# Pairwise field products: both halves' sums in one block, two product rings, another order of jobs

**Profiler page.** The page is one execution under the profiler, slowest core; times in us unless marked ns, Lnnn a source line. Parts: engine busy times, 40 slices in busy tenths (PEclk is TensorE's granted clock), DMA queues, the critical chain, the costliest instruction groups (busy, mean ns, idle before and its releaser), DMA issues.

```text
span 615.8 us, 7393 instructions
## 1 busy us (share of the span) xinstructions
PE 592.3 (96%) x3136; PEld 194.7 (32%) x3136; DVE 573.9 (93%) x496; ACT 11.4 (2%) x18; POOL 510.2 (83%) x124
## 2 busy tenths in 40 slices
PE   3999999999999999999999999999999999999997
PEld 1323333333333333333323323332333323333331
DVE  3889999999999989999989989998989989898995
ACT  0000000000000000000000000000000000000000
POOL 0468999999999959999959959995959959595992
PEclk9899999999999999999999999999999999999999
DMA  8999310010500100023050003205004041040000
GB/s 292 406 407 405 129 34 12 15 35 7 169 19 11 37 15 30 10 71 113 10 159 29 31 15 84 95 15 166 14 31 153 27 127 57 22 133 18 1 17 18
DMA packets 22864, 52.90 MB, mean 86 GB/s; under 512 B 2224, under 2 KB 10928, under 8 KB 22832
## 3 DMA queue, kind: packets, MB, share of 16 engines
q1 hardware_dynamic: 20384, 47.98, 22.9%
q10 hardware_dynamic: 2448, 4.46, 1.9%
HBM read 47.97 MB, written 4.46 MB: 85 GB/s over the span
## 4 chain that ended last, share of the span: by engine, by line
DVE 81%; POOL 8%; PE 6%; issue 2%; DMA 1%; POOLq 1%; SPq 0%; ACT 0%; DVEq 0%
DVE prod L320 81%; POOL prod L225 8%; PE tps L236 4%; PE rps L283 3%; DMA xs<-x_t 1%; POOLq L94 1%; SPq L137 0%; SPq L133 0%; ACT sums L198 0%; DVEq L319 0%
## 5 line engine op out<-in xcount | busy, mean ns | idle before, releaser
L225 POOL TENSOR_TENSOR prod<-prod 128x2048 f32<-128x2048 f32 x112 | 509.2, 4546 | 92.9 <-DVE prod L320 84.5
L320 DVE TENSOR_TENSOR prod<-tps,mult 128x1024 f32<-128x1024 f32 x464 | 536.2, 1217 | 23.7 <-PE tps L236 20.3
L236 PE MATMUL tps<-xs,weights 64*128 64x512 f32 x1920 | 450.1, 607 | 9.7 <-DMA xs<-x_t 5.5
L236 PEld LDWEIGHTS tps<-xs,weights 64*128 64x128 f32 x1920 | 169.0, 187 | 291.2 <-issue 206.1
L283 PE MATMUL rps<-prod,ones_quad 128*32 128x512 f32 x896 | 119.3, 604 | 10.7 <-POOL prod L225 10.7
L320 DVE TENSOR_TENSOR prod<-tps,xs 128x1024 f32<-128x1024 f32 x32 | 37.8, 1220 | 13.9 <-DMA xs<-x_t 7.7
L283 PEld LDWEIGHTS rps<-prod,ones_quad 128*32 128x32 f32 x896 | 17.6, 107 | 96.7 <-issue 72.9
L283 PE MATMUL rps<-prod,ones_pair 128*32 128x512 f32 x192 | 25.2, 604 | 0.0
L198 ACT ACTIVATE sums<-rps 128x512 f32<-128x512 f32 x17 | 10.1, 597 | 601.2 <-PE rps L283 601.2
L244 PE MATMUL tps<-xs,weights 64*64 64x512 f32 x128 | 15.6, 602 | 0.0
L283 PEld LDWEIGHTS rps<-prod,ones_pair 128*32 128x32 f32 x192 | 3.9, 108 | 18.0 <-DVE prod L320 14.4
## 6 DMA issues: line engine op xcount, KB each, us to landing
mult<-x_multipliers SPq DMA_DIRECT2D x22, 1024.0 KB, 9.1
xs<-x_t SPq DMA_DIRECT2D x32, 512.0 KB, 14.5
weights<-w_t SPq DMA_DIRECT2D x56, 128.0 KB, 2.1
sums_t<-sums ACTq DMA_DIRECT2D x17, 256.0 KB, 2.0
weights<-w_t SPq DMA_DIRECT2D x12, 64.0 KB, 1.7
```

What stands on the lines that cost most here:

```text
L225: nc.gpsimd.tensor_tensor(v[:, 0], v[:, 0], v[:, 1], ALU.add).then_inc(added, 1)
L236: last = nc.tensor.matmul(tps[:, buf, row, :], weights[E * row:E * row + E, slot, 128 * h:128 * h + 128], x_part(row, k, b, c), start=True ...
L320: nc.vector.tensor_tensor(prod[:, m % PBUF, h, c], tps[:, i % TBUF], multiplier(job, h, b, c), ALU.mult).then_inc(prod_ready, 1)
```

**Starting point.**

| what | value |
|---|---|
| time, median of 3 runs | 619.26 us (617.68 to 619.65) |
| profiled execution | 617.74 us, span 615.8 us |
| TensorE busy | 592.3 us (96%) |
| VectorE busy | 573.9 us (93%), 496 products |
| GpSimd busy | 510.2 us (83%), 112 adds |
| granted TensorE clock | 0.997 of full speed |

**Task.**

```python
row, col = np.triu_indices(32, k=1)
p = x[:, row]                       # x: [2048, 32, 64]
q = x[:, col]
out = jnp.einsum('bni,oni,bno->bn', p, kernel, q)   # kernel: [64, 496, 64]
```

**Change tried.** The ones-matmuls of both halves of job n - 1 stand in one block behind the T of both halves of job n. `prod` is split: `prod0` with a ring of four halves for the first products and the sums, `prod1` with a ring of three for the second products of quad jobs. TensorE waits for the add that frees a place of `prod1` before it makes the T that fills it; VectorE no longer waits for sums. Waits for x and multipliers are made once instead of each time. The chunks of a quad half come in the order of the first products, then the second. The jobs without adds stand in other places, and the multipliers follow their order. The constructor is given a DMA scratch of 4096.

```diff
-PBUF = 3
+H0BUF = 4
+H1BUF = 3
-SUM_LAG = 2
+SCRATCH = 4096
-JOBS = ([("pair", 7)] + quads(7, 0, 2) + [("diag", 0)] + quads(7, 2, 14)
-        + quads(6, 0, 6) + [("pair", 6)] + quads(6, 6, 12)
-        + quads(5, 0, 4) + [("diag", 1)] + quads(5, 4, 8) + [("pair", 5)] + quads(5, 8, 10)
-        + quads(4, 0, 4) + [("diag", 2)] + quads(4, 4, 6) + [("pair", 4)] + quads(4, 6, 8)
-        + quads(3, 0, 3) + [("diag", 3)] + quads(3, 3, 5) + [("pair", 3)] + quads(3, 5, 6)
-        + quads(2, 0, 2) + [("pair", 2)] + quads(2, 2, 4)
-        + quads(1, 0, 2) + [("pair", 1), ("pair", 0)])
+JOBS = ([("pair", 7)] + quads(7, 0, 2) + [("diag", 0)] + quads(7, 2, 8) + [("pair", 6)] + quads(7, 8, 14)
+        + [("pair", 5)] + quads(6, 0, 6) + [("pair", 4)] + quads(6, 6, 12)
+        + [("diag", 1)] + quads(5, 0, 6) + [("pair", 3)] + quads(5, 6, 10) + [("diag", 2)] + quads(4, 0, 6)
+        + [("pair", 2)] + quads(4, 6, 8) + quads(3, 0, 4) + [("diag", 3)] + quads(3, 4, 6) + quads(2, 0, 4)
+        + [("pair", 1)] + quads(1, 0, 2) + [("pair", 0)])
-QUAD_CHUNKS = [(0, 0), (1, 0), (0, 1), (1, 1)]
+QUAD_CHUNKS = [(0, 0), (0, 1), (1, 0), (1, 1)]
-        prod = sb("prod", [128, PBUF, 2, 2, 2, CH])
+        prod0 = sb("prod0", [128, H0BUF, 2, 2, CH])
+        prod1 = sb("prod1", [128, H1BUF, 2, 2, CH])
...
-                    v = prod[:, p].rearrange("p h c a n -> p h (c a n)")
-                    nc.gpsimd.tensor_tensor(v[:, 0], v[:, 0], v[:, 1], ALU.add).then_inc(added, 1)
+                    into = prod0[:, m % H0BUF].rearrange("p c a n -> p (c a n)")
+                    other = prod1[:, quads_before(m) % H1BUF].rearrange("p c a n -> p (c a n)")
+                    nc.gpsimd.tensor_tensor(into, into, other, ALU.add).then_inc(added, 1)
...
+                    if (h, c) == (1, 0) and quads_before(m) >= H1BUF:
+                        pe.wait_ge(added, quads_before(m) - H1BUF + 1)
...
-            for m in range(len(HALVES)):
-                half(m)
-                if m >= SUM_LAG:
-                    sum_half(m - SUM_LAG)
-            for m in range(len(HALVES) - SUM_LAG, len(HALVES)):
-                sum_half(m)
+            for n in range(NJ):
+                half(2 * n)
+                half(2 * n + 1)
+                if n >= 1:
+                    sum_half(2 * n - 2)
+                    sum_half(2 * n - 1)
+            sum_half(2 * NJ - 2)
+            sum_half(2 * NJ - 1)
...
-                if m >= PBUF:
-                    dve.wait_ge(half_summed, m - PBUF + 1)
                 for i, (h, c) in enumerate(chunks_of(job), chunks_before(m)):
                     dve.wait_ge(t_ready, i + 1)
-                    nc.vector.tensor_tensor(prod[:, m % PBUF, h, c], tps[:, i % TBUF], multiplier(job, h, b, c),
+                    into = prod1[:, quads_before(m) % H1BUF, c] if h else prod0[:, m % H0BUF, c]
+                    nc.vector.tensor_tensor(into, tps[:, i % TBUF], multiplier(job, h, b, c),
                                             ALU.mult).then_inc(prod_ready, 1)
```

More of the change, by code:

```diff
@@ L43 @@
 BANKS = len(HALVES) // PLACES
-QUAD_CHUNKS = [(0, 0), (1, 0), (0, 1), (1, 1)]
+QUAD_CHUNKS = [(0, 0), (0, 1), (1, 0), (1, 1)]
 PLAIN_CHUNKS = [(0, 0), (0, 1)]
-MULTIPLIERS = [("quad", 7, 0), ("diag", 0, 1), ("quad", 6, 1), ("quad", 5, 0), ("diag", 1, 1), ("quad", 4, 1),
-               ("diag", 2, 0), ("quad", 3, 0), ("diag", 3, 1), ("quad", 2, 1), ("quad", 1, 0)]
+MULTIPLIERS = [("quad", 7, 0), ("diag", 0, 1), ("quad", 6, 1), ("diag", 1, 0), ("quad", 5, 1), ("diag", 2, 0),
+               ("quad", 4, 1), ("quad", 3, 0), ("diag", 3, 1), ("quad", 2, 1), ("quad", 1, 0)]
 def chunks_of(job):
@@ L220, in _ @@
                 if JOBS[n][0] == "quad":
-                    p = m % PBUF
                     pool.wait_ge(prod_ready, chunks_before(m) + 4)
-                    v = prod[:, p].rearrange("p h c a n -> p h (c a n)")
-                    nc.gpsimd.tensor_tensor(v[:, 0], v[:, 0], v[:, 1], ALU.add).then_inc(added, 1)
+                    into = prod0[:, m % H0BUF].rearrange("p c a n -> p (c a n)")
+                    other = prod1[:, quads_before(m) % H1BUF].rearrange("p c a n -> p (c a n)")
+                    nc.gpsimd.tensor_tensor(into, into, other, ALU.add).then_inc(added, 1)
         @block.tensor
@@ L255, in half @@
                 for k in movers:
-                    pe.wait_ge(x_loaded[k][b], 16)
+                    if (k, b) not in seen:
+                        seen.add((k, b))
+                        pe.wait_ge(x_loaded[k][b], 16)
                 for i, (h, c) in enumerate(chunks_of(job), chunks_before(m)):
@@ L284, in sum_half @@
                                             ones[:, 28 - 4 * place:60 - 4 * place],
-                                            prod[:, m % PBUF, 0, q // 2, q % 2, :],
+                                            prod0[:, m % H0BUF, q // 2, q % 2, :],
                                             start=place == 0, stop=place == PLACES - 1)
                 last.then_inc(half_summed, 1)
-            for m in range(len(HALVES)):
-                half(m)
-                if m >= SUM_LAG:
-                    sum_half(m - SUM_LAG)
-            for m in range(len(HALVES) - SUM_LAG, len(HALVES)):
-                sum_half(m)
+            seen = set()
+            for n in range(NJ):
[6 more added lines that the diff above has]
+            sum_half(2 * NJ - 1)
         @block.vector
@@ L306, in multiplier @@
                 return mult[:, slot, :, part]
+            seen = set()
             for m, (n, b) in enumerate(HALVES):
                 job = JOBS[n]
[L310 to L314, removed]
-                if m >= PBUF:
-                    dve.wait_ge(half_summed, m - PBUF + 1)
+                if job[:2] + (b,) not in seen:
+                    seen.add(job[:2] + (b,))
+                    if job[0] == "pair":
+                        dve.wait_ge(x_loaded[2 * job[1] + 1][b], 16)
+                    else:
+                        i = multiplier_of(job)
+                        dve.wait_ge(mult_loaded[MULTIPLIERS[i][2]][b], 16 * nth_in_slot(i))
                 for i, (h, c) in enumerate(chunks_of(job), chunks_before(m)):
                     dve.wait_ge(t_ready, i + 1)
-                    nc.vector.tensor_tensor(prod[:, m % PBUF, h, c], tps[:, i % TBUF], multiplier(job, h, b, c),
+                    into = prod1[:, quads_before(m) % H1BUF, c] if h else prod0[:, m % H0BUF, c]
+                    nc.vector.tensor_tensor(into, tps[:, i % TBUF], multiplier(job, h, b, c),
                                             ALU.mult).then_inc(prod_ready, 1)
@@ L374 @@
     f32 = mybir.dt.float32
-    nc = bacc.Bacc("TRN2", target_bir_lowering=False, num_devices=1)
+    nc = bacc.Bacc("TRN2", target_bir_lowering=False, num_devices=1, dynamic_dma_scratch_size=SCRATCH)
     arrays = {"x_t": xt, "x_multipliers": xm, "w_t": w}
```

**After the run.** Slower: a run takes 4.5% more time than it did.

The changed kernel took 645.49 us (median; 645.25 to 646.97) against 619.38 us for the kernel before: ratio 1.0446, 95% interval 1.042 to 1.0472, so 26.1 us slower. The span of the profiled execution grew from 615.8 to 643.3 us, 27.5 us.

The account below looks back on a forecast made before the run. The prediction took the ring of three T buffers, joining TensorE and VectorE without slack, as the bound. 43 joints times 0.85 us added 37 us to the kernel before, giving 656 us, range 632 to 666.

Parts of the forecast that it names:

- where the wait comes: At the end of a quad job VectorE waits about 0.9 us; the place between the job's halves becomes free.
- 43 joints that count: Of 67 joints between jobs, some 20 beside jobs without adds and about four in the loading phase are left out.
- no slack: Between halves, the ring of three T buffers ties TensorE to VectorE's beat; 0.99 us of ones-matmuls just fits.
- what a joint costs: Between quad jobs: about 0.9 us of wait, 0.04 won back between halves; 0.85 each, 37 us over 43.
- VectorE's wait for sums: At VectorE's starts: dropping this wait gains nothing, since it wasn't the last to end.
- the jobs without adds keep their waits: Beside jobs without adds, VectorE's waits of 0.52 and 1.73 us stay unchanged, however the jobs are spread.
- The other side: The kernel gets faster, chance 0.16: second set hidden, ten waits of 2.25 us removed, ending near 598 us.
- The rival: Second set hides behind work counted as serial, ten 2.25 us waits go; near 598 us; faster had chance 0.16.

**Why the prediction was right, and too high by 11 us.**

**The cause.** The kernel became 26.1 us slower because the second set of ones-matmuls delays the first T of the next job. T, TensorE's product that VectorE multiplies, goes through three buffers, and the last T of a job can't start before VectorE has freed one; from there VectorE has only three products in hand, while TensorE has that T, the ones-matmuls and the next T to do one after the other. One set (0.99 us) fitted into this time, a block of two (1.85 us) doesn't. With the two sets put apart again, one behind each half of a job, and nothing else altered, the kernel took 618.74 us, against 645.49 with the block and 619.38 before the change. With half the columns in the second set the block was 0.42 us shorter, VectorE's wait at a joint (the place between two quad jobs) fell from 0.75 to 0.33 us, and the time to 622.28 us.

**Right: where the wait comes.** The prediction said that TensorE had no slack between one half and the next, that two sets at a joint would therefore make VectorE wait, that the waits would stand between jobs and not between the halves of one, at 43 joints that count, and that the loading phase would hide the first ones. The trace has a wait of 0.75 us between two quad jobs, none between halves; behind the first diag job there are 54 quad jobs in ten stretches, so 44 joints; and the first of them starts at 43.82 us, where it started at 43.86.

**Right, but not for the reason given: no slack.** The prediction had TensorE follow VectorE in the kernel before, the fourth T of a half waiting for the half's first product. Its weight load does wait for that product, but the matmuls don't come later for it. The four T that begin at 304.16 us start at 304.16, 305.12, 305.98 and 306.84, and the ones-matmuls come at once behind the fourth:

```profile
307.80 1.06 PE L283 MATMUL rps<-prod,ones_quad 128*32 128x512 f32 x8
```

The next T starts at 308.79. So TensorE takes 4.63 us for a half without waiting for VectorE, and VectorE, whose four products need 4 x 1.13 = 4.53, follows TensorE. TensorE makes a T in 0.86 to 0.96 us and VectorE uses one in 1.13. Over four T (3.64 us, from 304.16 to 307.80) TensorE gets ahead by about 0.9 us, nearly the 0.99 that one set takes. The three buffers bound that lead. In the changed kernel the first five T of a job start 0.86 to 0.96 us apart and the last three 1.13, as buffers come free: eight T don't give the lead for two sets.

**Too high: what a joint costs.** The prediction took 0.9 us of wait at the end of a job less 0.04 won between its halves, 0.85 net. Measured: a quad job went from 9.26 to 9.89 us, 0.63 more. Three sizes were off.
- The second set adds 0.86 us (the block takes 1.85, one set took 0.99), close to the 0.9.
- VectorE now starts 1.18 us after a job's first T starts, where 1.27 was read. The 1.27 was right for the kernel before, between quad halves too (304.16 to 305.44). There a wait instruction of its own, for T and for the sums, stood ahead of each half's products: it took 0.05 us, with 0.04 from its end to the product. In the changed kernel few are left, and none at the joints shown (rows below). So 0.10 us of the second set's 0.86 came back, which gives about the 0.75 of wait.
- A place between halves gives back 0.10, not 0.04. Eight products in one stretch take 9.14 us and one alone 1.22, so products follow each other every (9.14 - 1.22) / 7 = 1.13 us: each starts before the one ahead of it has ended. Where a set of ones-matmuls stood, a half took TensorE's 4.63 us instead of 4 x 1.13 = 4.53; the next product started only when the one before had ended. So a quad job lost 0.20 before (9.26 against 9.06), and loses 0.83 now (9.89), 0.63 more.

VectorE's wait instructions, the kernel before first (line, operation, times; shortest, median and longest in ns):

```profile
L319 DVEq EVENT_SEMAPHORE  x136: 21/50/50, 7.7 to 609.1; - x136
L330 DVEq EVENT_SEMAPHORE  x38: 21/21/21, 7.8 to 635.2; - x38
```

Over all joints, 44 x 0.63 = 27.7 us against a span longer by 27.5. What is left nearly cancels: the last job of each of the ten stretches gained 0.12 (9.14 against 9.26), and 5.2 us pass behind the last product where 4.2 did.

The Trainium skill has both figures for a product. "VectorE: DVE Perf Modes", in its section on the TRN2 errata, gives (N + 151) / 0.96 ns for a float32 tensor_tensor add, which for 1024 elements is an estimate of 1.22 us; the trace of the kernel before shows a mean of 1.217 for these multiplications. "Vector Engine (DVE) Microarchitecture Reference", in "Measured stream behaviour on trn2", gives 1.0417 ns a column and about 75 ns an instruction after queue overlap, an estimate of 1.14 us; the trace of the changed kernel has 1.13 where T was waiting.

**Right: VectorE's wait for sums was not the last to end.** Without it, but with the sets apart and the old job order, 144 products took 166.66 us, against 166.67 before. VectorE started 1.18 instead of 1.27 us after T there, but TensorE's 4.63 us a half set the pace in both.

**Right: the jobs without adds keep their waits.** From the end of a quad job over a pair job to the next quad job took 217.47 - 210.53 = 6.94 us before and 6.84 after. GpSimd's last add still holds up TensorE on the way (ten waits of PE for it, 4.2 us in all), and spreading the jobs out changes nothing in that. At two diag jobs the load of multipliers ended VectorE's wait, and the same way took 7.0 us. The time of the kernel with the sets apart was 618.74 us in the new job order and 617.15 in the old, with overlapping intervals.

**The other side did not come.** The rival, 598 us, wanted the second set to hide behind other work and the waits beside the jobs without adds to go. Neither happened: at a joint and beside a job without adds alike, the next T stands behind the second set, and with half of that set's columns VectorE's start came 0.42 us earlier in both places.

**What to carry to other kernels.**

Where a ring of buffers joins two engines, count for each place in the order what the producer must do between a freed buffer and the consumer's next start, and set it against the work that the consumer still has in the ring. Side work of the producer should be spread over such places, so that each holds no more than the lead that the producer has won there, which the ring bounds. Put together it cost 26 us here, though the block (1.85 us) is shorter than two single sets (2 x 0.99). "Perfetto Trace Analysis" of the Trainium skill advises, under "Matmul Optimizations", to run matmuls back to back in batches for the sake of the engine's power scaling. Here the granted clock was 0.997 of full speed with the sets apart and in a block, so a batch had nothing to win there.

**What was not expected.**

TensorE's busy share rose from 96% to 98% while the same 3136 matmuls ran, and the chain that ended last became 59% T matmuls. That does not make TensorE the limit of all that time: the last three T of a job started when VectorE freed a buffer (the weight loads at 319.28, 320.41 and 321.54, 1.13 us apart, each with 0.83 us idle ahead of it that a product ended). VectorE waits only for the last T of a job, the block and the first T of the next. In the kernel before it was the other way round: the chain was put down to VectorE (81%), yet TensorE had no pause in a stretch of quad jobs. The starts show this, the busy share and the chain don't.

VectorE can lose time without visible idle time. The trace of the kernel before shows 144 products without idle time in 166.67 us, which at one every 1.13 us would be 162.8. In each of the 36 halves about 0.10 us goes by, hidden behind the end of the product ahead or in passing the wait, before the first product starts.
